# The heavy attention stage rewritten from single batches to pairs of batches

## The diff under test

A loop iteration of `stage_heavy` now works on two batches (m is the pair, h the batch in it), with 8 iterations in place of 16. PSUM is one set of eight banks: one for the gather and the transposed null column (GB), two for values, output and scatter (XB), two for keys and the scores of h=0 (KB), two for the scores of h=1 and the transposes (TB), one for queries and head outputs (QB). The queries and keys of both batches are computed by products twice as wide. The scores are products on 64x64 tiles of the array (rows: head parity; columns: which of two chunks), without the zero blocks. The null value enters at the output product through a precomputed product of null value and output weight. The scatter takes 64 rows per batch, the two batches in the two halves of the rows; the constant `null_q` is added to x by GpSimd and subtracted from the selected rows. The multiplication by the reciprocal sums moves from VectorE to GpSimd, the scale of the scores into the copy of the queries, the negation into the maximum. Lines removed from the four engines' programs are those printed above; the diff below has the new ones.

```diff
-    c["count"] = np.arange(P, dtype=f).reshape(P, 1)
+    c["count"] = (np.arange(P) % NQ).astype(f).reshape(P, 1)
...
         sem = Semaphores(nc, K, "h_")
-        GC = NQ + 1 + NKV
+        M = B // 2
+        GC = NQ + NKV
         K1 = NKV + 1
...
-        rows = sb("rows", [NQ + 1, B, S])
-        gt = sb("gt", [NQ + 1, 2, S])
-        qp = sb("qp", [P, 2, H, NQ])
-        kt = sb("kt", [P, 2, HP, K1])
-        vv = sb("vv", [P, 2, H, DH])
-        mx = sb("mx", [P, 2, HP])
+        rows = sb("rows", [P, M, S])
+        gt = sb("gt", [P, S])
+        qt = sb("qt", [P, HP, 2, NQ])
+        kt = sb("kt", [P, HP, 2, K1])
+        vv = sb("vv", [P, 2, 2, H, DH])
         nb = sb("nb", [P, 2, HP])
         sums = sb("sums", [P, 2, HP])
         rs = sb("rs", [P, 2, HP])
         pr = sb("pr", [P, 2, HP, K1])
         pt = sb("pt", [P, 2, HP, 2, NQ])
-        pz = sb("pz", [HP, 2, 2, HP, NQ])
-        ot = sb("ot", [P, 2, HP, NQ])
-        hv = sb("hv", [NQ + 1, 2, E])
-        st6 = sb("st6", [P, NT, 6])
-        W_ = ctx.enter_context(nc.psum_tensor(tag + "h_ps", [P, 2, 4, BANK], F32))
+        pz = sb("pz", [HP, 2, 2, NQ])
+        ot = sb("ot", [P, HP, 2, NQ])
+        nvw = sb("nvw", [HP, 2, E])
+        hv = sb("hv", [P, E])
+        st6 = sb("st6", [P, 2 * NT, 6])
+        W_ = ctx.enter_context(nc.psum_tensor(tag + "h_ps", [P, 8, BANK], F32))
+        GB, XB, KB, TB, QB = 0, 1, 3, 5, 7
...
+            def null_rows():
+                for cc in range(2):
+                    for c in (cc, cc + 2):
+                        mm = nc.tensor.matmul(W_[0:HP, QB, cc * E:(cc + 1) * E], K["null_v"][:, HP * c:HP * (c + 1)],
+                                              K["wout_h"][:, c * E:(c + 1) * E], start=c < 2, stop=c >= 2)
+                mm.then_inc(p_w, 1)
+
+            def gather(m):
+                wait(pe, a_x, m)
+                wait(pe, v_p, m - 1)
+                for h in range(2):
+                    pe.wait_ge(s_y, 2 * m + h + 1)
+                    pe.wait_ge(s_g, 2 * m + h + 1)
+                    at = W_[:, GB, h * GW:(h + 1) * GW]
+                    for j in range(NT):
+                        nc.tensor.matmul(at, yl[:, h, j, :], g[:, h, j, :], start=(j == 0), stop=False)
+                        mm = nc.tensor.matmul(at, yh[:, h, j, :], g[:, h, j, :], start=False, stop=(j == NT - 1))
+                    mm.then_inc(p_g, 1)
+
+            def queries(m):
+                pe.wait_ge(a_x, m + 1)
+                if m == 0:
+                    pe.wait_ge(v_w, 1)
+                wait(pe, a_ot, m - 1)
+                for c in range(HP):
+                    mm = nc.tensor.matmul(W_[:, QB, c * P:(c + 1) * P], K["wq_h"][:, c * P:(c + 1) * P],
+                                          gx[:, :, 0:NQ], start=True, stop=True)
+                mm.then_inc(p_q, 1)
+
+            def keys(m):
+                wait(pe, a_e, 2 * m - 1)
+                for c in range(HP):
+                    mm = nc.tensor.matmul(W_[:, KB + c // 2, c % 2 * 2 * NKV:(c % 2 + 1) * 2 * NKV],
+                                          K["wk_h"][:, c * P:(c + 1) * P], gx[:, :, NQ:], start=True, stop=True)
+                    if c % 2:
+                        mm.then_inc(p_k, 1)
+
+            def contents(m):
+                wait(pe, v_x, m - 1)
+                for h in range(2):
+                    nc.tensor.matmul(W_[:, XB + h, :], gx[:, h, NQ:], K["wv_h"][:], start=True,
+                                     stop=True).then_inc(p_v, 1)
+
+            def scores(m):
+                if m == 0:
+                    pe.wait_ge(s_iv, 1)
+                pe.wait_ge(a_q, m + 1)
+                pe.wait_ge(a_k, 2 * m + 2)
+                for h in range(2):
+                    if h:
+                        wait(pe, a_p, 2 * m)
+                    for c2 in range(2):
+                        for e in range(2):
+                            for cc in range(2):
+                                r, c = slice(64 * e, 64 * e + 64), 2 * c2 + cc
+                                mm = nc.tensor.matmul(W_[64 * cc:64 * cc + 64, (KB, TB)[h] + e, c2 * K1:(c2 + 1) * K1],
+                                                      qt[r, c, h, :], kt[r, c, h, :], start=True, stop=True)
+                    mm.then_inc(p_r, 1)
+
+            def turn(m):
+                wait(pe, v_p, m)
+                pe.wait_ge(a_e, 2 * m + 2)
+                for h in range(2):
+                    pe.wait_ge(s_nm, 2 * m + h + 1)
+                    nc.tensor.transpose(W_[0:HP, GB, h * P:(h + 1) * P], pr[:, h, :, NKV], K["ident"][:])
+                    for s in range(HP):
+                        mm = nc.tensor.transpose(W_[:, TB + h, s * P:(s + 1) * P], pr[:, h, s, 0:NKV], K["ident"][:])
+                    mm.then_inc(p_n, 1)
+
+            def values(m):
+                pe.wait_ge(a_v, 2 * m + 2)
+                if m + 1 < M:
+                    pe.wait_ge(a_q, m + 2)
+                for h in range(2):
+                    pe.wait_ge(a_p, 2 * m + h + 1)
+                    for c in range(HP):
+                        for e in range(2):
+                            at = h * HP * NQ + c * NQ
+                            mm = nc.tensor.matmul(W_[64 * e:64 * e + 64, QB, at:at + NQ], vv[:, m % 2, h, 2 * c + e, :],
+                                                  pt[:, h, 2 * e + c // 2, c % 2, :], start=True, stop=True)
+                mm.then_inc(p_o, 1)
+
+            def output(m):
+                pe.wait_ge(a_ot, m + 1)
+                pe.wait_ge(v_p, m + 1)
+                pe.wait_ge(a_v, min(2 * m + 3, B))
+                for c in range(HP):
+                    nc.tensor.matmul(W_[:, XB, 0:E], ot[:, c].rearrange("p h q -> p (h q)"),
+                                     K["wout_h"][:, c * E:(c + 1) * E], start=(c == 0), stop=False)
+                for cc in range(2):
+                    mm = nc.tensor.matmul(W_[:, XB, 0:E], pz[:, cc].rearrange("p h q -> p (h q)"), nvw[:, cc, :],
+                                          start=False, stop=cc == 1)
+                mm.then_inc(p_h, 1)
+
+            def scatter(m):
+                pe.wait_ge(v_h, m + 1)
+                pe.wait_ge(v_t, m + 1)
+                pe.wait_ge(a_v, min(2 * m + 4, B))
                 for j in range(NT):
+                    for h in range(2):
+                        r = slice(64 * h, 64 * h + 64)
+                        mm = nc.tensor.matmul(W_[:, XB + h, j * P:(j + 1) * P], gt[r, j * P:(j + 1) * P], hv[r, :],
+                                              start=True, stop=True)
                 mm.then_inc(p_x, 1)
 
+            null_rows()
+            for n in range(M + 2):
+                if n < M:
+                    gather(n)
                 if n >= 2:
+                    scatter(n - 2)
+                if n < M:
+                    queries(n)
+                    keys(n)
+                if 1 <= n <= M:
+                    turn(n - 1)
+                if n < M:
+                    contents(n)
+                if 1 <= n <= M:
+                    values(n - 1)
+                if n < M:
+                    scores(n)
+                if 1 <= n <= M:
+                    output(n - 1)
 
...
+            def tokens(m):
+                act.wait_ge(p_g, 2 * m + 2)
+                wait(act, p_v, 2 * m)
+                nc.scalar.activation(gx[:], W_[:, GB, :].rearrange("p (h c) -> p h c", h=2)[:, :, 0:GC], ACT.Copy,
                                      scale=K["gam_h"][:, 0:1]).then_inc(a_x, 1)
 
+            def queries(m):
+                act.wait_ge(p_q, m + 1)
+                wait(act, p_r, 2 * m)
+                nc.scalar.activation(qt[:].rearrange("p c h q -> p (c h q)"), W_[:, QB, :], ACT.Copy,
+                                     scale=SCALE).then_inc(a_q, 1)
+
+            def keys(m):
+                for k in range(2):
+                    act.wait_ge(p_k, 2 * m + k + 1)
+                    nc.scalar.activation(kt[:, 2 * k:2 * k + 2, :, 0:NKV],
+                                         W_[:, KB + k, :].rearrange("p (c h k) -> p c h k", c=2, h=2),
+                                         ACT.Copy).then_inc(a_k, 1)
+
+            def contents(m):
+                wait(act, p_o, m - 1)
+                for h in range(2):
+                    act.wait_ge(p_v, 2 * m + h + 1)
+                    nc.scalar.activation(vv[:, m % 2, h], W_[:, XB + h, :].rearrange("p (h d) -> p h d", h=H),
+                                         ACT.Copy).then_inc(a_v, 1)
+
+            def exps(m, h, slots):
+                if slots[0] == 0:
+                    act.wait_ge(v_m, 2 * m + h + 1)
+                    wait(act, p_n, 2 * (m - 1) + h + 1)
+                for s in slots:
+                    ins = nc.scalar.activation(pr[:, h, s, :], W_[:, (KB, TB)[h] + s // 2, s % 2 * K1:(s % 2 + 1) * K1],
+                                               ACT.Exp, bias=nb[:, h, s:s + 1], accum_out=sums[:, h, s:s + 1])
+                if slots[-1] == HP - 1:
```

(225 more changed lines are left out.)

88 lines of the change are left out of this document (14 added, 74 removed).

## The computation

```python
def heavy_attn(xq, ctx, scores_kv, gamma, Wq, Wkv, Wout, null_kv):   # H=8 heads of DH=64
    b = xq.shape[0]
    xq = _rms(xq, gamma)
    ctx = _rms(ctx, gamma)
    q = (xq @ Wq.T).reshape(b, -1, H, DH).transpose(0, 2, 1, 3)
    kv = (ctx @ Wkv.T).reshape(b, -1, H, 2 * DH).transpose(0, 2, 1, 3)
    k, v = (kv[..., :DH], kv[..., DH:])
    v = v * scores_kv[:, None, :, None]
    ...
    k = jnp.concatenate([nk, k], axis=2)
    v = jnp.concatenate([nv, v], axis=2)
    sim = jnp.einsum('bhid,bhjd->bhij', q, k) * SCALE
    attn = jax.nn.softmax(sim, axis=-1)
    o = jnp.einsum('bhij,bhjd->bhid', attn, v)
    o = o.transpose(0, 2, 1, 3).reshape(b, -1, H * DH)
    return o @ Wout.T
...
xq = x[br, iq]        # 64 selected tokens
xkv = x[br, ikv]      # 128 selected tokens
heavy = heavy_attn(xq, xkv, skv, gamma, Wq, Wkv, Wout_h, null_kv)
heavy = heavy * sq[..., None]
out = jnp.broadcast_to(null_q[None, None, :], (b, n, d))
out = out.at[br, iq].set(heavy)
return out + light
```

## Baseline

| what | us |
|---|---|
| median of three executions (1933.26 to 1937.63) | 1935.32 |
| the profiled execution, its own time | 1933.7 |
| the profiled execution, span | 1931.9 |
| PE busy in the span | 1757.4 (91%) |
| DVE busy | 1497.1 (77%) |
| ACT busy | 1449.9 (75%) |
| POOL busy | 678.5 (35%) |
| first gather product of f2h, from the start of the span | 1776.5 |

### One profiled run, no edit

One profiled execution on the slowest core, in us unless ns is written; L12 is line 12 of the kernel. 1 busy time (PEld: TensorE's weight loads), 2 busy tenths in 40 slices (PEclk: granted clock), 3 DMA queues, 4 the chain that ended last, 5 costly groups with the idle time before them and its releaser, 6 DMA issues. The chain is left out here.

```text
span 1931.9 us, 68342 instructions
## 1 busy us (share of the span) xinstructions
PE 1757.4 (91%) x27689; PEld 1358.6 (70%) x27689; DVE 1497.1 (77%) x3602; ACT 1449.9 (75%) x4168; POOL 678.5 (35%) x798
## 2 busy tenths in 40 slices
PE   3888988887999999999979987889999999997998
PEld 1444444444788888888867865578888888886786
DVE  8999999998576787778876766757777777887664
ACT  4999999995788888887735547678888888773554
POOL 1010000001344445454444317344554555445331
PEclk7999999998999999999989999999999999998999
DMA  6565555540001010101020000001001010102011
GB/s 182 143 153 149 149 144 145 140 104 6 19 14 24 14 25 14 25 14 25 14 55 4 2 1 1 1 13 24 20 19 25 14 24 14 24 18 54 23 34 34
DMA packets 78210, 91.95 MB, mean 48 GB/s; under 512 B 11517, under 2 KB 67682, under 8 KB 77378
## 3 DMA queue, kind: packets, MB, share of 16 engines
q1 hardware_dynamic: 76602, 87.15, 18.2%
q10 hardware_dynamic: 1296, 0.44, 0.1%
HBM read 39.67 MB, written 31.10 MB: 37 GB/s over the span
## 5 line engine op out<-in xcount | busy, mean ns | idle before, releaser
L1481 POOL TENSOR_TENSOR f1l_pn<-f1l_p,f1l_rs 128x512 f32<-128x512 f32 (+1 forms) x256 | 207.6, 832 | 265.4 <-DVE f1l_rs L1185 264.2
L1481 POOL TENSOR_TENSOR f2l_pn<-f2l_p,f2l_rs 128x512 f32<-128x512 f32 (+1 forms) x256 | 207.6, 832 | 252.7 <-DVE f2l_rs L1185 252.6
L1065 ACT ACTIVATE f2l_p<-f2l_sm,f2l_nb 128x192 f32<-128x192 f32 x512 | 214.0, 443 | 44.3 <-DVE f2l_nb L1178 44.3
L1065 ACT ACTIVATE f1l_p<-f1l_sm,f1l_nb 128x192 f32<-128x192 f32 x512 | 213.7, 441 | 42.9 <-DVE f1l_nb L1178 42.9
L412 PE MATMUL r_acc<-r_pr,r_vp 128*32 128x128 f32 (+2 forms) x3584 | 193.7, 333 | 5.7 <-DVE r_pr L625 4.6
L522 ACT ACTIVATE r_pr<-r_far 128x1536 f32<-128x1536 f32 x128 | 194.6, 1521 | 4.2 <-PE r_far L396 4.0
L617 DVE SCALAR_TENSOR_TENSOR r_pr<-r_pr,k_lo,r_cap 128x512 f32<-128x512 f32 x256 | 180.4, 744 | 7.6 <-ACT r_pr L522 7.3
L625 DVE TENSOR_SCALAR r_pr<-r_pr,k_hi,k_lo 128x768 f32<-128x768 f32 x256 | 163.0, 677 | 0.0
L522 ACT ACTIVATE r_pr<-r_near 128x1024 f32<-128x1024 f32 x128 | 138.9, 1085 | 2.2 <-PE r_near L383 2.1
L1178 DVE TENSOR_REDUCE f2l_nb<-f2l_sm 128x4 f32<-128x768 f32 x128 | 115.9, 947 | 7.6 <-PE f2l_sm L885 7.5
L1178 DVE TENSOR_REDUCE f1l_nb<-f1l_sm 128x4 f32<-128x768 f32 x128 | 116.0, 947 | 6.7 <-PE f1l_sm L885 6.5
(11 more groups left out here) (500 smaller groups left out, 5334.2 us busy)
## 6 DMA issues: line engine op xcount, KB each, us to landing
rbf_rows<-r_part SPq DMA_DIRECT2D x112, 128.0 KB, 2.3
r_qs<-rbf_rows SPq DMA_DIRECT2D x60, 192.0 KB
r_ks<-rbf_rows SPq DMA_DIRECT2D x60, 192.0 KB
f1l_vs<-f1l_vv SPq DMA_DIRECT2D x64, 128.0 KB, 2.4
f2l_vs<-f2l_vv SPq DMA_DIRECT2D x64, 128.0 KB, 2.5
rbf_rows<-r_part SPq DMA_DIRECT2D x16, 384.0 KB, 3.1
rbf_rows<-r_part SPq DMA_DIRECT2D x16, 256.0 KB, 3.2
out<-k_x SPq DMA_DIRECT2D x16, 256.0 KB, 2.3
```

The lines of the kernel that those rows point to most:

```text
L1065: ins = nc.scalar.activation(p[:, u % 2, k, :], sm[:, u % 2, k // 2, k % 2 * PW:(k % 2 + 1) * PW], ACT.Exp, bias=nb[:, u % 2, k:k + 1], ac ...
L1481: ins = nc.gpsimd.tensor_tensor(pn[:, u % 2, at:at + HU * w].rearrange("p (k c) -> p k c", k=HU), p[:, u % 2, :, cols], r.broadcast_to([P, ...
```

## Timing with the edit

The edit saved 3.1% of the run time.

The changed kernel takes 1874.63 us (median of four executions, 1871.42 to 1877.24), the kernel before 1934.74 us (four executions). The ratio is 0.9687, with a 95% interval of 0.9665 to 0.9708: about 60 us less. The profiled execution of the changed kernel is the slowest of its four (1877.24 us, span 1875.2 us).

What follows compares the result with a forecast made beforehand. TensorE was taken to bound both heavy stages. Periods of 12.7 and 13.1 us a pair save about 36 and 33 us, fill and drain lose up to 2 us each: about 66 us saved, 1869 us, range 1845 to 1900.

Steps and rivals of the forecast that it cites:

- TensorE bounds the stage before.: In both heavy stages TensorE was taken as the bound, busy 49.81 of 50 us at full clock.
- TensorE's sum falls from 17.3 to about 12.3 us.: In the heavy stages' loop, cheaper products cut TensorE's work for a pair from 17.3 to about 12.3 us.
- Score tiles run side by side, as a record lasts 250 ns and costs 28.: Scores on 64x64 tiles overlap, 28 ns each though one lasts 250; 2 x 0.89 falls to about 0.9 us.
- Single buffers cost 0.4 us a pair in waits in f2h and 0.8 in f1h.: Between scores and values, single-buffered work was allowed 0.4 us a pair in f2h and 0.8 in f1h.
- Fill and drain lose no more than 2 us in each stage.: Start and end of each heavy stage, on a whole pair while TensorE waits, lose no more than 2 us.
- GpSimd near 10 us a pair.: GpSimd's work per pair rises from 6.0 to about 10 us with two normalisations (0.83 each) and the null addition.

## Review

### Why the prediction was right, and where its terms missed

The main cause of the 60 us is that TensorE, which was the bound of both heavy stages (f1h and f2h, the first and second use of the stage) and stayed it, has a shorter list of products: 12.66 us for a pair of batches in place of 17.28 us, with TensorE busy in 50.00 of 50 us. That is 73.9 us over 16 pairs, of which longer fill and drain gave 9.9 us back: 64 us. The medians show 60.1 us; the other 4 us lie outside the two stages, and why is open (that code took 1627.5 us in the profile before and 1626.5 to 1634.7 in the five others, so it differs by more than that between executions). Three runs that each put a price back on TensorE, and changed next to nothing else, lost it in the time: with both scatters in one half of the array's rows the kernel took 1891.36 us, with the scores as block-diagonal products on the whole array 1886.60 us, with the queries in 64-column products 1888.65 us, against 1874.95 us in the same call for a kernel with an unchanged TensorE list. That last kernel had the normalisation moved back from GpSimd to VectorE: relief of VectorE was worth nothing measurable. The three runs put back 2.54 of the 4.62 us that a pair gained; the rest is read from the chain of waits. In the first of them 3.3 us are TensorE's waits for VectorE in f1h, with a lower clock after one of them, so its 16.4 us are more than the 14.2 us that its scatter explains.

Point by point:

- *TensorE bounds the stage before.* Right. VectorE had 34.35, ScalarE 26.04 and GpSimd 17.50 of 50 us.
- *TensorE's sum falls from 17.3 to about 12.3 us.* Close, 0.36 us a pair too low. The savings of output (0.95 us), null value (0.5), scores (0.74), scatter (0.69) and queries (1.12) had been put at 1.0, 0.7, 0.9, 0.9 and 1.3, and each came out 0.05 to 0.21 us smaller, while the gather (0.21) and the products of probabilities and values (0.15) gained 0.36 us that the forecast did not count. A block of products that follows one with other tile sizes takes some 0.2 us more: the same four output products take 1.09 us behind 64x64 score tiles and 0.89 us behind whole-array scores. The page TensorEngine Tiling (Array Packing) of the Trainium skill, section Key Properties, says that changing the tiling mode drains TensorE; the time lost behind each change agrees, 0.2 us here. The estimate had priced each block from its neighbours' rates, without this. This is also a part of what pairing gains, as a pair has each block once in place of twice: the eight 64-column query products took 1.93 us in one block and 2.21 us before in two, so of the queries' 1.12 us only 0.84 came from the wider products.
- *Score tiles run side by side, as a record lasts 250 ns and costs 28.* The conclusion held, but this comparison does not show it: a product on the whole array also has a record of 275 ns, and eight of them took 0.89 us, 0.11 us each. What shows the gain is 1.04 us for the 32 records of a pair's tiles against 1.78 us for 16 whole-array records.
- *Single buffers cost 0.4 us a pair in waits in f2h and 0.8 in f1h.* Wrong: they cost nothing. In f2h every piece of the loop's chain starts where the last one ends, in f1h TensorE is busy 60.00 of 60 us, and the period is 12.66 us in both. The allowance happened to stand in for the 0.36 us of products in f2h, and made f1h 0.4 us a pair too slow (13.1 against 12.66). VectorE's list with the statistics of f1h, 51.03 of 60 us, did fit, with about 0.5 us to spare before the output products; with both scatters in one half of the rows that room was gone in three pairs, and TensorE waited about 1.1 us each time.
- *Fill and drain lose no more than 2 us in each stage.* This is the step that was mis-sized: they lost 6.3 us in f1h and 3.6 us in f2h, 9.9 us in place of 4. Of this 6.0 us are drain and 3.9 us fill (3.5 of them in f1h, where TensorE reached its full clock later). The forecast reasoned that cheaper products would pay for the pair's length. But in the drain the products are a small part: the last pair hands on through eight exponentials, GpSimd's normalisation (1.05 us, against 0.69 us on VectorE before), two 512-wide copies and a 1024-wide residual, in f1h also the statistics of eight tiles, in f2h a store of 512 KB in place of 256 KB (6.65 us from the last residual to the end, against 5.32), all with no other pair beneath. TensorE sits idle between and loses its clock: the granted clock was 0.81 in the last 25 us (0.95 before), and the last scatter took 2.09 us in place of 1.09. With the normalisation on VectorE the last scatter of f2h took 1.19 us and that stage was 2.1 us shorter, which shows a part of this; f1h gained nothing by it (118.8 against 118.4 us), and the split of the rest is read from the traces only.
- *GpSimd near 10 us a pair.* It is 11.3 us (44.76 us in 50), as the null addition takes 2.36 us and the normalisation 1.05 us, both above the 0.83 us per 512 columns that the price was taken from. With a period of 12.66 us this is room of about 10%.

The total, 1869 us forecast against 1874.63 us measured, is 6 us off. Inside the stages two errors nearly cancelled, which is luck: the loop gained 73.9 us where the forecast periods of 12.7 and 13.1 us give 70, and fill and drain lost 9.9 us where 4 had been put, so the stages gained 64 us of the 66 forecast. The other 4 us are those outside the stages.

### What to carry to other kernels

Where one engine is busy without a gap, price a rewrite by that engine's list alone, block by block from the chain of waits, and count the gains of the other engines as zero; then look for the in-order engine with the least room, as a short copy behind a slow instruction can stop the loop. Here TensorE's list got shorter by wider right-hand sides on one weight load, by tiles without zero blocks and by two half-height products side by side. Doubling the unit of a pipeline adds to its fill and drain, where every hand-off is exposed and the clock can fall: price these from a chain through a single unit, not from the steady loop.

### What the runs showed of the hardware

VectorE's comparison that builds the scatter's one-hot rows (L1863, 512 columns) became slower though its width did not change. It covers 128 partitions in place of 65, but that is not the cause, as some of its records still last 450 ns. The instruction's records in the changed kernel (duration in ns as minimum, median, maximum):

```profile
L1863 DVE TENSOR_SCALAR f1h_gt<-f1h_rows,k_count x8: 450/1072/1487, 1028.2 to 1118.1; 128x512 f32<-128x512 f32 x8
L1863 DVE TENSOR_SCALAR f2h_gt<-f2h_rows,k_count x8: 1256/1259/2694, 1772.5 to 1860.0; 128x512 f32<-128x512 f32 x8
```

In the kernel before it took 465 to 483 ns every time. In the drain the records in order of time (start us, us, engine, line) stand so:

```profile
1859.00 1.05 POOL L1825 TENSOR_TENSOR f2h_pr<-f2h_pr,f2h_rs 128x516 f32<-128x516 f32 x1 [0.29 <-DVE f2h_rs L1874]
1859.96 2.68 DVE L1863 TENSOR_SCALAR f2h_gt<-f2h_rows,k_count 128x512 f32<-128x512 f32 x1
1860.00 2.35 POOL L1830 TENSOR_TENSOR k_x<-k_x,k_null_q 128x1024 f32<-128x1024 f32 x1
```

The comparison starts while GpSimd's normalisation still runs, and ends at 1862.64 us, 0.29 us after the addition that follows on GpSimd without a gap (1862.35). So it did little in the meantime. With the normalisation moved back to VectorE, GpSimd runs only that addition at this place, and the comparison took 2.58 us in five of the eight pairs of f2h: it began 0.39 us after the addition (1783.56 against 1783.17) and ended 0.27 us after it (1786.14 against 1785.87). The page SBUF — State Buffer of the Trainium skill, section Who interferes with whom, says that VectorE in a two-port mode, which `tensor_scalar` can enter, and GpSimd contend for a shared port pair, and that whichever issues first has it for the whole instruction while the other stands still. That run agrees; in the drain shown above the comparison began 0.04 us ahead of the addition and stood still all the same, behind the normalisation that still ran. It cost the changed kernel nothing in the loop. In the drain of f2h it cost about 0.2 us: the copy of the null probabilities ended behind it at 1862.97 us and the output products began at 1863.07, though ScalarE's copy of the head outputs was done at 1862.83. With both scatters in one half of the rows it took 2.40 us in three pairs of f1h, and TensorE waited for it.
